# First attention, first half: the order of the mix table, the projections and the scores, and who adds up the last rotated heads

## The chip, the cores and the metric

The kernel runs on the 8 cores of one Trainium2 chip. Each core computes one of the 8 samples and exchanges nothing with the others. The time is that of the slowest core, in device microseconds (us). Engines: PE (TensorE, with its weight loads PEld), DVE (VectorE), ACT (ScalarE), POOL (GpSimd), and SP (SyncE), which here issues DMAs only.

## The reference, cut to what matters

A sample has 256 tokens of 128 channels. It runs through two layers, each with a modulated norm, an attention and experts. The change lies in the first attention: 16 heads of 64 dimensions, whose scores are mixed across heads by a small MLP before the softmax.

```
qkv = h @ w_qkv                                  # q, k, v of 16 heads
q, k = q * cos + rotate_half(q) * sin, the same for k
scores = q @ k.T / 8
kerple = -softplus(log_p) * log1p(softplus(log_a) * |i - j|)
refined = gelu([scores, kerple] @ w1 + b1) @ w2 + b2       # over the heads
weights = softmax(causal(scores + kerple + refined));  out = (weights @ v) @ w_o
```

## The kernel before

All engines' programs are written out by hand, in order, and tied together by semaphores (`wait_ge`, `then_inc`); no planner reorders anything. An engine that waits holds up everything behind it in its own program.

The 256 tokens are two halves of 128. The 16 heads are four quads of four heads (`QUADS`). For each half and quad these steps follow one another:

- **Projection** (`pe_project`, L454): PE multiplies the quad's query and key weights with the half's activations into one of two PSUM banks (`proj_ps`, taken in turn). Each is 8 matmul instructions in the trace. It waits until the bank is free: `rope_parts` counts the quads that DVE has read.
- **Products** (`dve_rope`, L467): one DVE instruction multiplies the bank with the cosines and the sines into one of two buffers (`parts`), once the rotation that used that buffer has been added up (`rope_done`).
- **Sums** (`pool_rope`, L475 and L476): two POOL instructions add the products into `qk`.
- **Scores** (`pe_score`, L499): PE multiplies queries with keys. For half 0 all four quads use the same four PSUM banks, so a quad's scores wait until ACT has copied out those of the quad before (`s_act`).
- **Copy** (`act_scores`, L517): one ACT instruction writes the scores to SBUF.

PE's order in half 0 is: projections of quads 0, 1, 2; scores of quad 0; projection 3; scores 1; projection 0 of half 1; scores 2; projection 1 of half 1; scores 3; five matmuls on a spare tile (`keep_warm`, L138); then the first transposes (L564) of the head-mixing MLP.

In DVE's order the rotation's products stand between two tables of the distance term: the mix table (`dve_mix_table`, L406) behind the products of quad 0, and the add table (`dve_add_table`, L409 and L412) behind the products of quad 1 of half 1. Both scale what ACT has computed (L366, two instructions). Behind the add table comes `dve_tb` (L579), which copies the MLP's first transposed scores, and the MLP's first matmul (`pe_hidden`, L592) waits for it.

SP waits for the mix table (`tabs`), then issues six DMAs (`sp_windows`, L430) that lay windows of that table into the MLP's input, and behind them the loads of the value weights and of small tensors of the experts. `pe_hidden` waits for the windows (`mix_laid`) at three of its steps.

Of the kernel before, what the change touches and what calls it, by code (L numbers as in the profile page):

```python
# [7 lines left out]
ALU = mybir.AluOpType  # L8
# [20 lines left out]
QUADS = H0 // 4  # L29
# [60 lines left out]
def tokens(h):  # L90
    return slice(P * h, P * h + P)


def since(eng, sem, value):
    if value > 0:
        eng.wait_ge(sem, value)


class Kit:


    def __init__(self, nc, ctx):
        self.nc, self.ctx, self.d = nc, ctx, {}
# [4 lines left out]
    def sem(self, name):  # L108
        return self.ctx.enter_context(self.nc.semaphore(name))
# [189 lines left out]
class Attention0:  # L299
# [3 lines left out]
    def __init__(self, k, norms):  # L303
        self.k, self.norms = k, norms
        sem = k.sem

        self.w_v = k.sb("w_v_o", [P, H0 * D0])
        self.w_o = self.w_v.rearrange("p (c n) -> p c n", c=PAIRS)
        self.rope = k.sb("rope0", [P, HALVES, 2, P])
        self.mlp_w = k.sb("mlp_w", [P, 2 * P + P // 2])  # L310
        self.w1a, self.w1b, self.w2 = self.mlp_w[:, 0:P], self.mlp_w[:, P:2 * P], self.mlp_w[:, 2 * P:]
        self.cols = k.head_cols
        self.soft = k.sb("softplus", [P, 3, 2])
        self.v = k.sb("v", [P, HALVES, H0 * D0])

        weights = Place(k.e1_flat)
        self.w_qk = weights.take([P, QUADS, 4, P])
        self.parts = weights.take([P, 2, 2, 4, P])
        self.ta, self.tb = weights.take([P, UCOLS]), weights.take([P, UCOLS])
        self.qk = k.qk_place.rearrange("p (n t) -> p n t", n=NQ)  # L320
        self.o = self.qk[:, 0:PAIRS, :]
        self.hid = k.sb("hidden", [P, 2, 2 * L])


        self.scores = k.score_place.rearrange("p (g h i) -> p g h i", h=H0, i=RUN)
        self.turned_probs = k.score_place.rearrange("p (b h t) -> p b h t", b=HALVES + 1, h=H0)
        self.probs = k.probs_place
        self.top, self.tot, self.inv, self.wait_cell = (
            k.sb(n, [P, UNITS]) for n in ("row_max", "row_sum", "inv_row_sum", "wait_cell"))
        self.add_tab, self.mix_tab = k.sb("kerple_bias_mask", [P, SPAN]), k.sb("kerple_shifted", [P, SPAN])  # L330
        self.dist = k.e0_place.take([P, 3, SPAN])
        self.columns = k.e0_place.take([P, SPAN])

        b = k.bank
        self.proj_ps = b[0:2]
        self.quad_ps = [k.banks[:, 4 * BANK * i:4 * BANK * (i + 1)].rearrange("p (n s) -> p n s", n=4) for i in range(2)]
        self.t_ps, self.hid_ps = (b[2], b[5], b[4]), b[6:8]

        self.tail_ps = (b[0:2], b[6:8])
        self.qk_loaded = [sem(f"a0_qk_loaded{i}") for i in range(QUADS)]  # L340
        self.rope_loaded0 = sem("a0_rope_loaded0")
        (self.rope_loaded1, self.dist_ready, self.mlp_loaded, self.v_loaded, self.o_loaded) = (
            sem(f"a0_{n}") for n in ("rope_loaded1", "dist_ready", "mlp_loaded", "v_loaded", "o_loaded"))
        (self.soft_step, self.lns, self.tab_scaled, self.tabs, self.zeroed) = (
            sem(f"a0_{n}") for n in ("soft_step", "lns", "tab_scaled", "tabs", "zeroed"))
        self.mix_laid = [sem(f"a0_mix_laid{i}") for i in range(len(self.WINDOWS))]
        (self.proj_done, self.rope_parts, self.rope_done, self.s_done, self.s_act, self.s_dve, self.v_done,
         self.v_out) = (sem(f"a0_{n}") for n in ("proj", "rope_parts", "rope", "s", "s_act", "s_dve", "v", "v_out"))
        (self.t_done, self.ta_out, self.tb_out, self.hid_done, self.gelu_done, self.logit_done, self.logit_out,
         self.shift_pool, self.shift_dve, self.summed) = (sem(f"a0_{n}") for n in (  # L350
             "t", "ta_out", "tb_out", "hid", "gelu", "logit", "logit_out", "shift_pool", "shift_dve", "summed"))
        (self.exp_done, self.inv_ready, self.probs_ready, self.pool_ready, self.turn_done, self.turn_even, self.turn_odd, self.pv_done, self.o_low,
         self.o_high, self.wo_done, self.x_done) = (sem(f"a0_{n}") for n in (
             "exp", "inv", "probs", "probs_pool", "turn", "turn_even", "turn_odd", "pv", "o_low", "o_high", "wo", "x"))
# [103 lines left out]
    def dve_rope(self, dve, h, g):  # L458

        at = QUADS * h + g  # L460
        if g == 0:
            dve.wait_ge((self.rope_loaded0, self.rope_loaded1)[h], 16)
        dve.wait_ge(self.proj_done, at + 1)
        since(dve, self.rope_done, at - 1)
        tables = self.rope[:, h].unsqueeze(2).broadcast_to([P, 2, 4, P])
        places = self.proj_ps[g % 2].rearrange("p (n t) -> p n t", n=4).unsqueeze(1).broadcast_to([P, 2, 4, P])
        dve.tensor_tensor(self.parts[:, g % 2], places, tables, ALU.mult).then_inc(self.rope_parts, 1)  # L467

    def pool_rope(self, pool, h, g):

        pool.wait_ge(self.rope_parts, QUADS * h + g + 1)
        low, high = slice(0, 4, 2), slice(1, 4, 2)
        by_cos, by_sin = self.parts[:, g % 2, 0], self.parts[:, g % 2, 1]
        turned = self.qk[:, 4 * g:4 * g + 4, tokens(h)]
        pool.tensor_tensor(turned[:, low], by_cos[:, low], by_sin[:, high], ALU.subtract)  # L475
        pool.tensor_tensor(turned[:, high], by_cos[:, high], by_sin[:, low], ALU.add).then_inc(self.rope_done, 1)  # L476

    def score_banks(self, h, g):

# [1 line left out]

    def pe_score(self, pe, h, g):

        pe.wait_ge(self.rope_done, QUADS * h + g + 1)
        if h == 0:
            since(pe, self.s_act, g)
        elif g == 0:
            pe.wait_ge(self.logit_out, sum(len(s) for s in STEPS[:STEPS_LOW - 2]))
            pe.wait_ge(self.rope_parts, HALVES * QUADS)
        elif g == 1:  # L490
            pe.wait_ge(self.logit_out, UPB)
        else:
            pe.wait_ge(self.s_act, QUADS + g - 1)
            pe.wait_ge(self.s_dve, g - 1)
        for kb in range(h + 1):
            for half in range(2):
                for hh in range(4):
                    r = slice(32 * hh, 32 * hh + 32)
                    mm = pe.matmul(self.score_banks(h, g)[:, hh, P * kb:P * kb + P], self.qk[r, 4 * g + 2 + half, tokens(kb)],  # L499
                                   self.qk[r, 4 * g + half, tokens(h)], start=(half == 0), stop=(half == 1),  # L500
                                   skip_group_check=True)
        mm.then_inc(self.s_done, 1)
# [939 lines left out]
def build(nc, k):  # L1442
# [19 lines left out]
    norms = [Norm(k, 0, [b[3]]), Norm(k, 1, [b[4], b[3], b[0]])]  # L1462
    setup, a0, e0, a1, e1 = Setup(k), Attention0(k, norms), Experts0(k, norms), Attention1(k, norms), Experts1(k)
# [3 lines left out]
    def hx(h):  # L1467
        return k.h[:, tokens(h)]
# [49 lines left out]
    def _(pool):  # L1518
# [8 lines left out]
        a0.pool_future(pool)  # L1527
        for h in range(HALVES):
            for g in range(QUADS):
                a0.pool_rope(pool, h, g)  # L1530
        for g in range(GROUPS // 2):
            a0.pool_shift(pool, g)
        for g in range(GROUPS // 2 + 1):
# [105 lines left out]
    def _(dve):  # L1639
# [17 lines left out]
        a0.dve_softplus(dve)  # L1657
        norms[1].dve_scale(dve, AT_A0, hx(1))
        norms[1].dve_modulate(dve, AT_A0, hx(1), 0, 0)
        a0.dve_rope(dve, 0, 0)  # L1660
        a0.dve_mix_table(dve)
        for g in range(1, QUADS):
            a0.dve_rope(dve, 0, g)
        a0.dve_rope(dve, 1, 0)
        a0.dve_rope(dve, 1, 1)
        a0.dve_add_table(dve)
# [23 lines left out]
        for n in range(STEPS_LOW, len(STEPS)):  # L1690
            at = n - STEPS_LOW
# [173 lines left out]
    def _(pe):  # L1865
# [14 lines left out]
        keep_warm(pe, k, 3)  # L1880
        for g in range(QUADS):
            a0.pe_project(pe, 0, g)
            if g == 2:

                pe.wait_ge(norms[1].steps, 4)
                pe.wait_ge(setup.copied, 1)
            if g >= 2:
                a0.pe_score(pe, 0, g - 2)
        for g in range(2):
            a0.pe_project(pe, 1, g)  # L1890
            a0.pe_score(pe, 0, QUADS - 2 + g)
# [18 lines left out]
        for n in range(STEPS_LOW, len(STEPS)):  # L1910
            at = n - STEPS_LOW
# [261 lines left out]
```

## Time and profile before

| | before |
|---|---|
| median of 3 runs | 239.15 us (238.16 to 241.88) |
| profiled execution, its own time | 240.63 us |
| its span on the slowest core (core 3) | 238.8 us |
| spans of the 8 cores | 235.9 to 238.8 us |
| PE busy in the span | 220.7 us (92%) |
| DVE, ACT, POOL busy | 69%, 47%, 31% |
| the chain that ended last: PE, DVE, ACT, POOL | 74%, 15%, 4%, 2% |
| mean granted TensorE clock, core 3 | 0.977 |

The span runs from the first to the last instruction of one core. A busy share is an average over the whole span; what a step costs is read from the stretch in which it lies. The chain is the work that ended last, followed back from the last instruction to whatever released it. Starts in the rows are microseconds from the start of the core's span.

### The profile page before, as it was taken

Reading aid. Unit: us, or ns where it says so; the run is one execution under the profiler, and the core shown is the slowest. Engines: PE = TensorE matmul, PEld = TensorE weight load, DVE = VectorE, ACT = ScalarE, POOL = GpSimd, SP = SyncE. Lnnn points to the kernel's source line nnn. Section 1 sums busy time; section 2 is a strip of 40 time slices with the busy share of each in tenths; the row PEclk is TensorE's granted clock in tenths of the full one; section 3 lists DMA queues with packets and bytes.
Section 4 is the critical chain, followed back from the end, with each engine's and each line's share of the span. In section 5 each row is a group of like instructions: output and inputs, shape, how many; then the busy total and the mean of one; then the engine's idle time right before and its main releaser. Section 6 shows DMA issues by size and latency. Waiting matters only on the chain.

```text
span 238.8 us, 5323 instructions; the slowest of 8 cores (235.9 to 238.8 us)
## 1 busy us (share of the span) xinstructions
PE 220.7 (92%) x1873; PEld 193.6 (81%) x1873; DVE 164.6 (69%) x649; ACT 113.3 (47%) x319; POOL 73.3 (31%) x115
## 2 busy tenths in 40 slices
PE   8998988897989977999999999979879999999995
PEld 7987946564877566999999977858769999999994
DVE  2387576459746699467886875977368776668874
ACT  6522233349514671212134753857534655555662
POOL 4578333003320624003000330244015424523540
PEclk9999999999999999999999999997999988899998
DMA  7879999400700089994000031000000000000000
GB/s 153 166 195 199 202 244 371 188 0 8 275 0 1 3 291 305 299 338 178 0 4 0 4 108 67 4 0 0 3 0 1 3 1 3 0 4 0 0 14 11
DMA packets 8361, 21.75 MB, mean 91 GB/s; under 512 B 1712, under 2 KB 6064, under 8 KB 7568
## 3 DMA queue, kind: packets, MB, share of 16 engines
q1 hardware_dynamic: 7616, 20.50, 29.3%
q10 hardware_dynamic: 720, 0.92, 1.7%
q8 instruction: 15, 0.25, 0.4%
q14 instruction: 10, 0.08, 0.1%
HBM read 18.41 MB, written 0.13 MB: 78 GB/s over the span
## 4 chain that ended last, share of the span: by engine, by line
PE 74%; DVE 15%; issue 4%; ACT 4%; POOL 2%; DVEq 0%
PE bank L1298 12%; PE bank L1324 12%; PE bank L821 8%; PE bank L592 7%; PE bank L608 4%; PE bank L138 4%; PE bank L853 3%; PE bank L454 3%; PE bank L499 3%; PE bank L727 2%; PE bank L564 2%; PE bank L1099 2%; DVE logits_probs L1015 2%; PE bank L1068 2%; PE bank L741 2%
## 5 line engine op out<-in xcount | busy, mean ns | idle before, releaser
L1308 ACT ACTIVATE scores<-bank,pars 128x128 f32<-128x128 f32 x128 | 36.4, 370 | 30.2 <-PE bank L1298 30.2
L1324 PE MATMUL bank<-e_w,scores 128*128 128x128 f32 x256 | 35.5, 285 | 1.8 <-DVE scores L1352 1.5
L1298 PE MATMUL bank<-scores,e_w 128*128 128x128 f32 x256 | 35.7, 285 | 0.0
L1324 PEld LDWEIGHTS bank<-e_w,scores 128*128 128x128 f32 x256 | 32.6, 200 | 2.4 <-issue 1.8
L1298 PEld LDWEIGHTS bank<-scores,e_w 128*128 128x128 f32 x256 | 32.3, 199 | 0.2 <-issue 0.2
L821 PE MATMUL bank<-qk,e_w 128*128 128x128 f32 (+1 forms) x192 | 26.0, 278 | 0.0
L821 PEld LDWEIGHTS bank<-qk,e_w 128*128 128x128 f32 (+1 forms) x192 | 22.9, 182 | 0.7 <-issue 0.3
L592 PE MATMUL bank<-e_w,mlp_w 128*128 128x256 f32 (+4 forms) x88 | 20.7, 357 | 2.9 <-DVE e_w L579 1.5
L830 ACT ACTIVATE rope_parts<-bank 128x256 f32<-128x256 f32 (+1 forms) x24 | 9.1, 379 | 26.9 <-PE bank L821 22.2
L574 ACT ACTIVATE e_w<-bank 64x256 f32<-64x256 f32 (+4 forms) x22 | 7.4, 337 | 28.2 <-PE bank L564 28.2
L592 PEld LDWEIGHTS bank<-e_w,mlp_w 128*128 128x128 f32 x88 | 14.1, 189 | 8.0 <-ACT e_w L574 5.4
L1025 ACT ACTIVATE logits_probs<-logits_probs 128x128 f32<-128x128 f32 (+1 forms) x32 | 14.2, 445 | 5.9 <-DVE logits_probs L1015 5.9
L1252 POOL TENSOR_SCALAR scores<-scores,pars 128x128 f32<-128x128 f32 x24 | 10.9, 459 | 19.8 <-DVE scores L1259 19.8
L138 PE MATMUL bank<-spare 128*128 128x128 f32 x80 | 15.9, 343 | 1.0 <-DVE spare L1640 1.0
L662 POOL TENSOR_TENSOR logits_probs<-logits_probs,inv_row_sum 128x256 f32<-128x256 f32 (+5 forms) x8 | 7.9, 993 | 26.7 <-DVE inv_row_sum L669 26.7
L1041 POOL TENSOR_SCALAR logits_probs<-logits_probs 128x128 f32<-128x128 f32 (+1 forms) x9 | 7.1, 794 | 28.7 <-DVE logits_probs L1049 28.7
L1352 DVE SCALAR_TENSOR_TENSOR scores<-bank,r_comb,scores 128x128 f32<-128x128 f32 x30 | 10.4, 347 | 7.6 <-PE bank L1324 7.0
L579 DVE COPY e_w<-bank 64x256 f32<-64x256 f32 (+4 forms) x22 | 8.3, 379 | 10.0 <-PE bank L564 9.7
L138 PEld LDWEIGHTS bank<-spare 128*128 128x128 f32 x80 | 13.6, 245 | 1.9 <-DVE spare L1640 1.0
L600 ACT ACTIVATE hidden<-bank,cols 128x512 f32<-128x512 f32 (+4 forms) x22 | 13.1, 595 | 1.4 <-PE bank L592 1.4
L608 PE MATMUL bank<-hidden,mlp_w 128*64 128x256 f32 (+4 forms) x88 | 12.6, 366 | 0.8 <-ACT hidden L600 0.8
L467 DVE TENSOR_TENSOR e_w<-bank,rope 128x1024 f32<-128x1024 f32 x8 | 9.8, 1224 | 4.8 <-PE bank L454 4.7
(177 smaller groups left out, 446.7 us busy)
## 6 DMA issues: line engine op xcount, KB each, us to landing
e_w<-in_e_w SPq DMA_DIRECT2D x4, 2048.0 KB, 19.4
e_w<-in_e_w SPq DMA_DIRECT2D x4, 960.0 KB, 12.3
e_w<-kerple_shifted SPq DMA_DIRECT2D x2, 1024.0 KB, 11.6
a_w<-in_a_w SPq DMA_DIRECT2D x1, 1041.0 KB, 7.8
e_w<-in_w_qk SPq DMA_DIRECT2D x4, 256.0 KB, 7.5
e_w<-in_b_rows SPq DMA_DIRECT2D x1, 1024.0 KB, 6.0
e_w<-kerple_shifted SPq DMA_DIRECT2D x2, 256.0 KB, 4.0
w_v_o<-in_w_v SPq DMA_DIRECT2D x1, 512.0 KB, 15.5
```

Of the source, the lines that this page charges most:

```text
L138: pe.matmul((k.spare_ps if bank is None else bank)[:, 0:P], k.spare, k.spare, start=True, stop=True)
L467: dve.tensor_tensor(self.parts[:, g % 2], places, tables, ALU.mult).then_inc(self.rope_parts, 1)
L592: mm = pe.matmul(side_by_side(self.hid_ps[n % 2][:, a * w:a * w + w], STEPS[n]), weights, step_columns(values, STEPS[n]), start=True, stop ...
L600: act.activation(self.hid[:, n % 2, 0:2 * w], self.hid_ps[n % 2][:, 0:2 * w], ACT.Gelu, bias=self.cols[:, 3:4])\
L608: mm = pe.matmul(self.step_ps(n)[64 * half:64 * half + 64, 0:w], self.w2, self.hid[:, n % 2, half * w:half * w + w], start=False, stop=Tru ...
L821: mm = pe.matmul(self.up_place(h, u)[:, j, a, :], self.w[:, e, c0:c0 + n], self.xe[:, e, :], start=True, stop=True)
L1025: op = act.activation(self.probs[:, at % self.SLOTS, cols], self.masked[:, at % self.MASKED, cols], ACT.Exp, scale=-1.0, bias=self.low[:, ...
L1252: return eng.tensor_scalar(self.xe[:, g % self.XS, :], src, self.par(l, e), self.par(l, E1 + e), ALU.mult, ALU.add)
L1298: mm = pe.matmul(self.h_ps[g % self.UPS][:, P * fc:P * fc + P], self.w[:, i // HALVES, e, P * fc:P * fc + P], self.xe[:, g % self.XS, :], ...
L1308: op = act.activation(self.hid[:, g % self.HS, fc, :], self.h_ps[g % self.UPS][:, P * fc:P * fc + P], ACT.Gelu, bias=self.par(i // HALVES, ...
L1324: mm = pe.matmul(self.y_ps[g % 2][:, 0:P], self.hid[:, g % self.HS, fc, :], self.w[:, i // HALVES, e, F1 + P * fc:F1 + P * fc + P], start= ...
L1352: dve.scalar_tensor_tensor(dst, y, comb, self.acc, ALU.mult, ALU.add).then_inc(self.tw_done, 1)
```

## The change

The mix table moves ahead of the products of quad 0 on DVE. On PE all four projections of half 0 stand ahead of its first scores. POOL leaves out the sums of half 0's quad 3 (heads 12 to 15); DVE does them, behind the products of that quad, and counts them on a semaphore of its own (`rope_done_dve`). The waits on `rope_done` count one fewer from there on (`by_pool`), and the scores of quad 3 and the products of half 1's quad 1, which reuse the buffer, wait for the new semaphore too.

```diff
     def dve_rope(self, dve, h, g):
...
-        since(dve, self.rope_done, at - 1)
+        since(dve, self.rope_done, self.by_pool(at - 1))
+        if at == self.ROPE_DVE + 2:
+            dve.wait_ge(self.rope_done_dve, 1)
...
+    ROPE_DVE = QUADS - 1
+    def by_pool(self, quads):
+        return quads - (quads > self.ROPE_DVE)
...
-        pool.tensor_tensor(turned[:, low], by_cos[:, low], by_sin[:, high], ALU.subtract)
-        pool.tensor_tensor(turned[:, high], by_cos[:, high], by_sin[:, low], ALU.add).then_inc(self.rope_done, 1)
+        eng.tensor_tensor(turned[:, low], by_cos[:, low], by_sin[:, high], ALU.subtract)
+        return eng.tensor_tensor(turned[:, high], by_cos[:, high], by_sin[:, low], ALU.add)
+    def pool_rope(self, pool, h, g):
+        self.rope_sum(pool, h, g).then_inc(self.rope_done, 1)
+    def dve_rope_sum(self, dve):
+        self.rope_sum(dve, 0, self.ROPE_DVE).then_inc(self.rope_done_dve, 1)
...
     def pe_score(self, pe, h, g):
-        pe.wait_ge(self.rope_done, QUADS * h + g + 1)
+        pe.wait_ge(self.rope_done, self.by_pool(QUADS * h + g + 1))
+        if h == 0 and g == self.ROPE_DVE:
+            pe.wait_ge(self.rope_done_dve, 1)
...
     # gpsimd
-                a0.pool_rope(pool, h, g)
+                if h > 0 or g != a0.ROPE_DVE:
+                    a0.pool_rope(pool, h, g)
...
     # vector
-        a0.dve_rope(dve, 0, 0)
         a0.dve_mix_table(dve)
-        for g in range(1, QUADS):
+        for g in range(QUADS):
             a0.dve_rope(dve, 0, g)
+        a0.dve_rope_sum(dve)
         a0.dve_rope(dve, 1, 0)
...
     # tensor
         for g in range(QUADS):
             a0.pe_project(pe, 0, g)
-            if g == 2:
-                pe.wait_ge(norms[1].steps, 4)
-                pe.wait_ge(setup.copied, 1)
-            if g >= 2:
-                a0.pe_score(pe, 0, g - 2)
+        pe.wait_ge(norms[1].steps, 4)
+        pe.wait_ge(setup.copied, 1)
+        a0.pe_score(pe, 0, 0)
+        a0.pe_score(pe, 0, 1)
         for g in range(2):
             a0.pe_project(pe, 1, g)
             a0.pe_score(pe, 0, QUADS - 2 + g)
```

## Rows read from the trace of the kernel before

**Rows 1.** Spans and granted clock of two of the eight cores.

```profile
core 0: 236.0 us, clock 0.986
core 3: 238.8 us, clock 0.977
```

**Rows 2.** Chain of waits, core 3, 9 to 25 us: start, duration, engine, output, line.

```profile
9.92 1.72 PE bank L454 x8
...
11.73 1.24 DVE e_w L467
...
13.04 0.89 POOL qk L475
13.93 0.69 POOL qk L476
...
14.76 0.73 PE bank L499 x16
15.49 1.09 PE bank L454 x8
16.58 0.66 PE bank L499 x16
...
18.98 1.10 PE bank L454 x8
...
20.11 1.23 DVE e_w L467
...
21.76 1.08 DVE kerple_bias_mask L412
...
22.87 0.31 DVE e_w L579
...
24.39 1.09 PE bank L454 x8
```

**Rows 3.** Timeline of DVE, core 3: start, duration, line, operation, shapes, count, [idle before].

```profile
12.88 0.47 DVE L406 TENSOR_SCALAR kerple_shifted<-kerple_shifted,softplus 128x504 f32<-128x504 f32 x1
13.37 2.58 DVE L467 TENSOR_TENSOR e_w<-bank,rope 128x1024 f32<-128x1024 f32 x2
16.62 1.22 DVE L467 TENSOR_TENSOR e_w<-bank,rope 128x1024 f32<-128x1024 f32 x1 [0.67 <-PE bank L454]
```

**Rows 4.** Timeline of PE, core 3, two groups with the idle time before them.

```profile
9.71 4.69 PE L454 MATMUL bank<-h,e_w 128*128 128x128 f32 x24
...
23.31 0.68 PE L592 MATMUL bank<-e_w,mlp_w 128*128 128x128 f32 x4 [0.91 <-DVE e_w L579]
```

**Rows 5.** Timeline of ACT, core 3: second distance table, first copy of scores.

```profile
10.06 0.70 ACT L366 ACTIVATE kerple_shifted<-e_w,softplus 128x504 f32<-128x504 f32 x1
...
15.55 0.60 ACT L517 ACTIVATE scores<-bank 128x512 f32<-128x512 f32 x1 [3.27 <-PE bank L499]
```

**Rows 6.** Timeline of POOL, core 3: sums of quads 1, 2 and, last, of half 1.

```profile
14.67 0.73 POOL L475 TENSOR_TENSOR qk<-e_w 128x256 f32<-128x256 f32 x1
...
16.73 0.72 POOL L476 TENSOR_TENSOR qk<-e_w 128x256 f32<-128x256 f32 x1
...
22.26 1.16 POOL L476 TENSOR_TENSOR qk<-e_w 128x256 f32<-128x256 f32 x1
```

**Rows 7.** Groups by line and form, DVE: busy us, mean ns of one.

```profile
L842 DVE SCALAR_TENSOR_TENSOR qk<-rope_parts,bank 128x256 f32<-128x256 f32 x16 | 6.7, 421 | 0.6
```

**Rows 8.** Timeline of SP, core 3: issues of the mix windows.

```profile
13.38 5.22 SPq L430 DMA_DIRECT2D e_w<-kerple_shifted  x6
```

**Rows 9.** Busy time by stretch, core 3: PE, PEld, DVE, ACT, POOL, granted clock, DMA share, GB/s.

```profile
10.00:13.00 3.00, 3.00 (x16) 3.00 (x15) 1.27 (x2) 2.25 (x4) 0.00 (x0) 1.00 0.72 162
13.00:16.00 3.00, 2.64 (x31) 2.32 (x31) 2.80 (x3) 0.45 (x1) 2.90 (x4) 1.00 0.54 147
```

**Rows 10.** Timelines of ACT, DVE and PE on core 0.

```profile
9.08 0.70 ACT L366 ACTIVATE kerple_shifted<-e_w,softplus 128x504 f32<-128x504 f32 x1
...
9.47 1.23 DVE L467 TENSOR_TENSOR e_w<-bank,rope 128x1024 f32<-128x1024 f32 x1 [0.47 <-PE bank L454]
...
12.50 0.73 PE L499 MATMUL bank<-qk 32*128 32x128 f32 x16 [0.53 <-POOL qk L476]
```

More of the change, by code:

```diff
@@ L346, in __init__ @@
         self.mix_laid = [sem(f"a0_mix_laid{i}") for i in range(len(self.WINDOWS))]
-        (self.proj_done, self.rope_parts, self.rope_done, self.s_done, self.s_act, self.s_dve, self.v_done,
-         self.v_out) = (sem(f"a0_{n}") for n in ("proj", "rope_parts", "rope", "s", "s_act", "s_dve", "v", "v_out"))
+        (self.proj_done, self.rope_parts, self.rope_done, self.rope_done_dve, self.s_done, self.s_act, self.s_dve, self.v_done,
+         self.v_out) = (sem(f"a0_{n}") for n in ("proj", "rope_parts", "rope", "rope_dve", "s", "s_act", "s_dve", "v", "v_out"))
         (self.t_done, self.ta_out, self.tb_out, self.hid_done, self.gelu_done, self.logit_done, self.logit_out,
@@ L467, in dve_rope, with rope_sum @@
         dve.tensor_tensor(self.parts[:, g % 2], places, tables, ALU.mult).then_inc(self.rope_parts, 1)
-    def pool_rope(self, pool, h, g):
-        pool.wait_ge(self.rope_parts, QUADS * h + g + 1)
+    ROPE_DVE = QUADS - 1
+    def by_pool(self, quads):
+        return quads - (quads > self.ROPE_DVE)
+    def rope_sum(self, eng, h, g):
+        eng.wait_ge(self.rope_parts, QUADS * h + g + 1)
         low, high = slice(0, 4, 2), slice(1, 4, 2)
```

## The prediction

> **What bounds the kernel now.** I read the spans of the cores first: core 3 is the slowest and 2.8 us behind core 0 [rows 1], so core 3 is the one whose path counts. Then the chain of waits, in the stretch that the change touches [rows 2]. The reader should see three things in it. Up to 14.76 us the path goes from the first projection through DVE's products and POOL's sums to the first scores. From 14.76 to 20.08 us it is PE alone: scores 0, projection 3, scores 1, two more pairs of the same two pieces, with no idle time between them; that is four scores less the last one and three projections, 5.3 us of pure PE work. From 20.11 us it is DVE: the products of half 1's quad 1, the add table, the copy for the MLP, and only then PE again at 23.31. Behind it I looked for a wait on a DMA down to the end of the span and found none named, so a delay at 23.31 us should travel to the end, and a gain too.
>
> Then the timelines of the engines, for what the chain hides. DVE sits idle until the first projection ends and starts the mix table only behind the first products [rows 3]. ACT has that table ready at 10.06 + 0.70 = 10.76 us [rows 5], 1 us before the first products at 11.73 [rows 2].
>
> **The mix table ahead of the products.** One DVE instruction of 0.47 us moves from 12.88 to about 10.87 us and ends at 11.34, in front of products that start at 11.73: on core 3 it costs nothing, its cover being DVE's wait for projection 0. What it frees is small. Products 1 started at 13.37, 0.02 us behind the table [rows 3], but projection 1 could not have been done much sooner: projection 0 ends at 11.64, and at its pace of 1.72 us [rows 2] the next ends at 13.36. So I take products 1 at 13.37 as before; the other bound, if projection 1 were long done, is 12.95 + 0.02, which is 0.4 us earlier. The first POOL sum took 0.89 us beside the mix table and 0.73 us later [rows 2, 6]; without that neighbour quad 0 is added up near 14.45 instead of 14.62. SP's six issues start near 11.4 instead of 13.38 us [rows 8], and the loads queued behind them on SP come 2 us sooner too. No one in the stretch waits for any of them, so I put nothing down for that.
>
> **All projections ahead of the scores.** Projection 3 needs its bank, that is, products 1 done: 13.37 + 1.22 = 14.59 us. A DVE end reaches PE 0.13 us later (22.87 + 0.31 = 23.18, and PE starts at 23.31) [rows 2, 4]. So it starts at 14.72, where scores 0 started at 14.76: the projection does not fill an idle stretch, it takes the scores' place. The new order from there, with the durations of [rows 2]:
>
> - projection 3, 1.09: 14.72 to 15.81
> - scores 0, 0.73: to 16.54 (quad 0's sums, 14.45, are long there)
> - a gap. Scores 1 use the same banks and wait for ACT's copy. ACT starts 0.06 us behind the scores' end (15.49 to 15.55) and takes 0.60 [rows 2, 5]; with 0.13 back to PE that is 0.79: to 17.33. Before, projection 3 stood in this gap
> - scores 1, 0.66: to 17.99; projection 0 of half 1, 1.09: to 19.08; scores 2, 0.66: to 19.74; projection 1 of half 1, 1.10: to 20.84
>
> Before, that projection ended at 18.98 + 1.10 = 20.08 us. The path moves by **+0.76 us**. In general, the order loses the gap of 0.79 less what projection 3 gains over the old start of scores 0. That lead is 0.04 us here. It can hardly pass 0.5: from the end of products 0, scores 0 came 0.09 + 0.89 + 0.69 + 0.14 = 1.81 us later [rows 2], and products 1 alone take 1.22 plus 0.13. So the change costs at least 0.79 - 0.46 = 0.3 us wherever the rest holds.
>
> **Sums of quad 3 on DVE.** Two instructions of 128x256. No row has this exact form; the nearest takes 0.42 us [rows 7], so 0.85 us for both. The low bound is nothing on the path; the high bound is 2 x 1.16 = 2.3 us, if they stretch as a POOL sum did beside the add table [rows 6]. Where they lie: products 2 run from 14.73 as before; products 3 wait for projection 3 (15.81) and for POOL's sums of quad 1 (14.67 + 0.73 + 0.73, about 16.09), so they run 16.2 to 17.4 instead of 16.62 to 17.84 [rows 3], and the sums end near 18.3. Behind them on DVE wait the products of half 1's quad 0, whose projection ends at 19.08: slack 0.8 us. Scores 3 come at 20.84: slack 2.5 us. POOL loses 1.45 us of work that was on no path. So this part costs and gives nothing; a cover of 0.8 us stands on DVE.
>
> **From there on.** Products of half 1's quad 1 at 20.87 instead of 20.11, add table, copy, first MLP matmul at 24.07 instead of 23.31: +0.76. ACT's last copy (about 21.6 to 22.2), the spare matmuls and the first transposes end near 23.1, when DVE is still in the add table (to about 23.6), so PE's side is not what ends last. The loads that SP issues later wait on PE steps and shift along.
>
> **The clock.** A group of 8 matmul instructions of one projection took 1.72 us at 9.92 and 1.09 us at 15.49 [rows 2], though the granted clock shows 1.00, its full level of 2.4 GHz, for both stretches [rows 9]; the step between the two paces lies near 13 us and the new gap of 0.79 us behind it. An idle time of 0.91 us ahead of 23.31 [rows 4] left the projection at 24.39 at 1.09 us, so I charge the gap its length and no clock.
> [...]
>
> **The sum.** Mix table 0, order of the projections +0.76, sums 0: span 238.8 + 0.76, near 239.6. The profiled execution took 240.63 us, 1.8 more than its span; with the same surround it would be 241.4. It stood 1.5 us above the median of the runs, 239.15, so on that scale I predict 239.15 + 0.76 = **239.9 us**.
>
> **The rivals.**
> - *The mix table waits for ScalarE on a core whose clock steps up early.* On core 0 ACT ends that table at 9.78, while the first products started at 9.47 [rows 10]. Now they wait: 9.78 + 0.1 + 0.47 = 10.35, products 0 and 1 end at 12.8, projection 3 starts at 12.93 against 12.50 for scores 0 before: +0.43 + 0.79 = +1.2 us. It counts if the slowest core of a run is of this kind: 240.4 us. Against it: core 0 is 2.8 us ahead [rows 1]. Chance 0.12.
> - *VectorE becomes the bound.* Sums stretched to 2.3 us end at 19.7, 0.6 us past projection 0 of half 1; products then end near 20.95 and quad 1's start 0.1 us late on top: 240.1 us. Against: nothing two-input runs beside them for that long. Chance 0.07.
> - *A small gain.* Products 1 start at 12.97 and a later MLP step was held by the windows, which now land 2 us sooner: +0.3 less up to 0.6: about 238.9 us. For: POOL and DVE are both relieved. Against: PE starts 0.13 us behind DVE's copy, not behind a DMA. Chance 0.08.
> - *Slower by over 2%.* The new gap drops PE to the slow pace, and it stays there as long as it did at the start, about 12 us (1.04 to 13 us in this trace): 12 x (1 - 1.09/1.72) = 4.4 us, with 0.76 a time of 244.3. It decides only if a gap of 0.8 us at this place is enough, which the 0.91 us further on was not. Chance 0.03.
> - *Faster by over 2%* needs 4.8 us from a stretch in which PE has 0.36 us of idle time; only a clock step that comes 4 us earlier in the slowest core could do it. Chance 0.02.
>
> **How the numbers follow.** The forecast, +0.3 to +0.9 us, keeps 0.68. The costs reach from -0.3 to +1.2 us. The three runs before lie from 1.0 below to 2.7 above their median, so the range takes in -0.3 - 0.6 on the low side and +1.2 + 0.9 on the high side: 238.2 to 242.0. Two per cent, 4.8 us, is about what a measurement of this kernel can tell from no change. Within it lie the forecast and the first three rivals, 0.95; faster 0.02, slower 0.03.
>
> **What would show it.** In the changed kernel's chain: projection 3 directly behind the first three, scores 0 about 1 us later than before on the slowest core, an idle PE of 0.7 to 0.8 us between scores 0 and 1 that ACT's L517 ends, then no idle time to the end of half 1's second projection. DVE: L406 in the idle time before the first products, the two sums of about 0.42 us each with idle time behind them. The first L592 should start about 0.8 us later, counted from the first products. Wrong would be: no idle time between scores 0 and 1; products of half 1 that wait for the sums; a matmul group of 1.7 us behind the gap; or a first L592 that waits for a DMA.

## The result, and the profile after

The changed kernel takes **243.42 us** (median) against 239.48 us of the kernel before, timed side by side; the ratio is 1.0143 [1.0111, 1.0175]. That median is of all six executions, three of which were in a slower state; the other three have a median of 242.98 us, every ratio here is of fast executions alone, and one trace, that of the kernel with the value weights later, is of a slow one. So the change makes the kernel slower by 1.4%, some 3.4 us. The prediction had 239.9 us and a range that ended at 242.0: the sign was right, the size was not.

In the code of after, lines from 467 on have moved: products are L469 (L467 before), sums L483 and L484 (L475, L476), scores L515 (L499), their copy L533 (L517), transposes L580 (L564), the MLP's first matmul L608 (L592), its copy on DVE L595 (L579), the logits L638 (L622).

Spans and clocks of four cores, after:

```profile
core 0: 239.3 us, clock 0.986
...
core 3: 241.2 us, clock 0.986
...
core 5: 241.5 us, clock 0.986
core 6: 234.7 us, clock 0.999
```

Cores 3 and 5 end last. Core 5 is the fair one to compare: before, it had a span of 238.0 us and started the same stretch as late as core 3. First the chain of waits where the order was changed (start, duration, what), core 5:

```profile
14.72 1.13 PE bank L454 x8
15.85 0.70 PE bank L515 x16
...
16.57 0.60 ACT scores L533
...
17.31 0.73 PE bank L515 x16
18.04 1.09 PE bank L454 x8
19.12 0.66 PE bank L515 x16
19.78 1.10 PE bank L454 x8
...
20.91 1.23 DVE e_w L469
...
22.56 1.08 DVE kerple_bias_mask L412
...
24.12 0.68 PE bank L608 x4
```

This is [rows 2] in the new order. Projection 3 stands where scores 0 stood, PE then waits for ACT's copy, and the MLP's first matmul comes at 24.12 instead of 23.31 us [rows 4]. DVE's timeline on the same core (start, duration, line, operation, shapes, count, idle time before):

```profile
10.77 0.48 DVE L406 TENSOR_SCALAR kerple_shifted<-kerple_shifted,softplus 128x504 f32<-128x504 f32 x1 [0.81 <-ACT kerple_shifted L366]
...
17.42 0.42 DVE L483 TENSOR_TENSOR qk<-e_w 128x256 f32<-128x256 f32 x1
17.76 0.42 DVE L484 TENSOR_TENSOR qk<-e_w 128x256 f32<-128x256 f32 x1
19.22 1.23 DVE L469 TENSOR_TENSOR e_w<-bank,rope 128x1024 f32<-128x1024 f32 x1 [1.04 <-issue]
...
31.61 0.19 DVE L638 CUSTOM_DVE_ANT_0 logits_probs<-bank,kerple_bias_mask 128x32 f32<-128x32 f32 x1 [0.37 <-issue]
```

The mix table sits in idle time, and so do the two sums. The last row is new: among the first four logits DVE stands still for 0.37 us and waits for nothing that the profile shows. It does so on all eight cores after, and on none before.

The larger part comes later. PE in the scores of half 1, core 5, after:

```profile
41.22 1.61 PE L515 MATMUL bank<-qk 32*128 32x128 f32 x46 [0.76 <-DVE row_max L638]
44.56 3.14 PE L515 MATMUL bank<-qk 32*128 32x128 f32 x50 [1.73 <-issue]
```

The same view of the kernel before, core 5:

```profile
39.97 3.24 PE L499 MATMUL bank<-qk 32*128 32x128 f32 x96 [0.76 <-DVE row_max L622]
```

Before, 96 matmuls run in one piece of 3.24 us. After, PE stops behind the 46th for 1.73 us, and the 50 that follow take 3.14 us where 1.7 would do. Busy time by stretch, core 5, after (PE, PEld, DVE, ACT, POOL, granted clock, DMA share, GB/s), tells why those 50 are slow:

```profile
41.20:42.80 1.60, 1.58 (x46) 1.44 (x47) 0.35 (x1) 0.35 (x1) 0.99 (x1) 1.00 1.01 385
42.80:44.50 1.70, 0.03 (x2) 0.00 (x0) 0.34 (x1) 0.25 (x1) 0.00 (x0) 0.98 0.92 380
44.50:47.80 3.30, 3.24 (x51) 3.02 (x51) 0.76 (x2) 0.66 (x2) 0.00 (x0) 0.50 0.09 33
```

Behind the stop the granted clock is 0.50, that is 1.2 instead of 2.4 GHz. And the DMA share is at 0.9 to 1.0 up to the moment at which PE goes on.

The lag of after behind before, for the same instruction on core 5 (starts, us), puts it together:

| instruction | before | after | lag |
|---|---|---|---|
| scores 0 of half 0 | 14.74 | 15.78 | +1.04 |
| first matmul of the MLP | 23.30 | 24.12 | +0.82 |
| transposes behind the first logits | 30.61 | 31.85 | +1.24 |
| second matmul behind the scores of half 1 (L531, now L547) | 43.67 | 48.25 | +4.58 |
| transposes of a later stage (L1068, now L1084) | 167.08 | 170.93 | +3.85 |
| end of the span | 238.0 | 241.5 | +3.5 |

So: +0.8 as forecast at the MLP's first matmul, +0.4 from DVE's pause, +1.7 from PE's stop, +1.6 behind it (nearly all of it the clock), then 0.7 us given back near 165 us and 0.35 later. What gives back near 165 us is a stretch at half clock that every kernel here has on most cores; on core 5 it is shorter after. Busy time by stretch, core 5, before and then after, the sixth figure is the clock:

```profile
157.00:171.00 14.00, 11.60 (x90) 9.29 (x89) 8.16 (x42) 8.36 (x23) 4.44 (x7) 0.76 0.00 0
```

```profile
157.00:171.00 14.00, 11.60 (x89) 9.12 (x88) 11.96 (x63) 8.52 (x27) 6.64 (x10) 0.88 0.00 0
```

**What PE waits for.** The page of after lists, among the DMA queues (packets, MB, share of 16 engines):

```profile
q8 instruction: 15, 0.25, 0.4%
```

Fifteen packets of 16 KB. I read them as loads of PE's program: PE has by far the longest (1,873 matmuls and as many weight loads), and it is PE that stops at them. (q14, below, is another queue of this kind, with packets of 8 KB.) The Trainium skill, page "Runtime: NRT & Kernel Launch", section "Instruction fetch mechanics", says that instructions are refilled in blocks of 16 KiB, 256 to a block, over a DMA queue of the engine's own, and that the cost of crossing a block is mostly hidden. Size and number agree (by that page's 256 to a block, an estimate, 3,746 instructions are 14.6 blocks); "hidden" holds for before, but not for after. The instruction queues of core 5 after, from 27 to 42 us, where q8 has no packet, and then from 42 to 43.2 us:

```profile
q14 instruction: 1, 0.01, 0.3%
```

```profile
q8 instruction: 1, 0.02, 4.7%
```

The kernel before has that packet ten us sooner (core 5, 28 to 34 us):

```profile
q8 instruction: 1, 0.02, 1.4%
```

It is the second of the fifteen. After, it starts at 42.1, 0.7 us ahead of PE's stop, and ends at 43.0 us, inside it; PE goes on 1.5 us behind its end. The same holds in the traces of all 13 kernels of this document (104 cores): on the 13 cores that stop behind the 46th matmul (one of them, with the sums on DVE and the old order, by 0.1 us only), the packet ends at most 1.4 us before PE gets there, and PE goes on 1.1 to 1.5 us behind the packet's end; on the 91 others it ends 2.5 us or more ahead, and PE does not stop. The eight cores of after, by the start of the first packet:

| core | first packet | second packet | PE's stop |
|---|---|---|---|
| 7, 1, 6, 4 | 20.3 to 22.5 | 29.4 to 31.3 | none |
| 2 | 23.2 | 34.7 | none |
| 0 | 23.6 | 40.1 | 1.44 us |
| 3 | 26.0 | 41.8 | 1.44 us |
| 5 | 25.5 | 42.1 | 1.73 us |

In this table a first load from 23 us on goes with a late second one; and a second load that has not started by about 31 us meets the four loads of the experts' weights (3.8 MB, issued from 28 to 30 us on), the last of which land at 43 to 46 us. That is the theory: **the change makes PE's instruction loads late, and PE runs dry.** The rivals: the new order of PE or the mix table costs this by itself; or the sums on DVE do.

### The profile page after: what moved, and what is told of

Same layout as the page of the kernel before. It is cut to its first block, busy times and chain, and to the rows that moved or that the text cites. A ratio compares the mean times of both kernels' runs of the same rounds, so it can differ in the third digit from the quotient of the medians.

```text
span 241.5 us, 5323 instructions; the slowest of 8 cores (234.7 to 241.5 us)
## 1 busy us (share of the span) xinstructions
PE 219.6 (91%) x1873; PEld 191.8 (79%) x1873; DVE 165.6 (69%) x651; ACT 113.4 (47%) x319; POOL 71.7 (30%) x113
## 4 chain that ended last, share of the span: by engine, by line
PE 73%; DVE 15%; issue 5%; ACT 4%; POOL 1%; DVEq 0%
PE bank L1314 11%; PE bank L1340 11%; PE bank L837 8%; PE bank L608 6%; PE bank L624 4%; PE bank L454 4%; PE bank L515 3%; PE bank L869 3%; PE bank L138 3%; PE bank L743 2%; PE bank L580 2%; PE bank L1115 2%; DVE logits_probs L1031 2%; PE bank L757 1%; PE bank L1084 1%
## 5 line engine op out<-in xcount | busy, mean ns | idle before, releaser
L1340 PE MATMUL bank<-e_w,scores 128*128 128x128 f32 x256 | 33.9, 276 | 1.8 <-DVE scores L1368 1.5
L1314 PE MATMUL bank<-scores,e_w 128*128 128x128 f32 x256 | 34.3, 278 | 0.0
L1340 PEld LDWEIGHTS bank<-e_w,scores 128*128 128x128 f32 x256 | 31.1, 192 | 2.4 <-issue 1.8
L1314 PEld LDWEIGHTS bank<-scores,e_w 128*128 128x128 f32 x256 | 31.1, 192 | 0.2 <-issue 0.2
L608 PE MATMUL bank<-e_w,mlp_w 128*128 128x256 f32 (+4 forms) x88 | 20.7, 357 | 2.9 <-DVE e_w L595 1.5
L590 ACT ACTIVATE e_w<-bank 64x256 f32<-64x256 f32 (+4 forms) x22 | 7.4, 338 | 28.7 <-PE bank L580 28.7
L608 PEld LDWEIGHTS bank<-e_w,mlp_w 128*128 128x128 f32 x88 | 14.1, 189 | 8.0 <-ACT e_w L590 5.4
L138 PE MATMUL bank<-spare 128*128 128x128 f32 x80 | 15.1, 330 | 1.0 <-DVE spare L1657 1.0
L1057 POOL TENSOR_SCALAR logits_probs<-logits_probs 128x128 f32<-128x128 f32 (+1 forms) x9 | 7.1, 793 | 28.7 <-DVE logits_probs L1065 28.7
L595 DVE COPY e_w<-bank 64x256 f32<-64x256 f32 (+4 forms) x22 | 8.3, 379 | 10.1 <-PE bank L580 9.8
L138 PEld LDWEIGHTS bank<-spare 128*128 128x128 f32 x80 | 12.8, 232 | 1.9 <-DVE spare L1657 1.0
L264 POOL TENSOR_TENSOR r_exps<-euler,r_shifted 128x4 f32<-128x4 f32 (+1 forms) x10 | 12.5, 1250 | 0.8
## 6 DMA issues: line engine op xcount, KB each, us to landing
w_v_o<-in_w_v SPq DMA_DIRECT2D x1, 512.0 KB, 14.6
```

The source lines that it names most:

```text
L138: pe.matmul((k.spare_ps if bank is None else bank)[:, 0:P], k.spare, k.spare, start=True, stop=True)
L264: pool.tensor_tensor(self.exps[:, b, :], self.k.euler[:, 0:self.E], self.shifted[:, b, :], ALU.pow)\
L608: mm = pe.matmul(side_by_side(self.hid_ps[n % 2][:, a * w:a * w + w], STEPS[n]), weights, step_columns(values, STEPS[n]), start=True, stop ...
L1314: mm = pe.matmul(self.h_ps[g % self.UPS][:, P * fc:P * fc + P], self.w[:, i // HALVES, e, P * fc:P * fc + P], self.xe[:, g % self.XS, :], ...
L1340: mm = pe.matmul(self.y_ps[g % 2][:, 0:P], self.hid[:, g % self.HS, fc, :], self.w[:, i // HALVES, e, F1 + P * fc:F1 + P * fc + P], start= ...
```

## The experiments

**The experts' weights later.** One wait is added to after on SP, so that these loads come at 36 to 38 us:

```diff
         sp.wait_ge(a0.tabs, 2)
+        sp.wait_ge(a0.hid_done, STEPS_LOW)
         for i in range(E0 // 2):
```

> The changed kernel with one more wait on SP: the four loads of the first experts' weights are issued only when the MLP's first six steps of half 0 are done. Theory 1 (PE runs out of instructions in the scores of half 1 because its instruction load waits behind these transfers): no idle time of 1.4 to 1.7 us inside those scores on any core, no half clock behind it, and what is left over the kernel before is the 0.8 us of the new order and 0.4 us of a DVE stall: ratio 1.003 to 1.006, near 240.6 us. Theory 2 (the stall belongs to the new order of PE's program, whatever the DMAs do): the stall stays, ratio 1.013 to 1.015, near 243 us.

Measured: 240.22 us, 1.0017 [0.9998, 1.0036], less than the 1.003 to 1.006 expected. The stop is gone on all cores. PE and, below, DVE on core 4, which starts this stretch as late as core 5 after:

```profile
41.21 3.24 PE L515 MATMUL bank<-qk 32*128 32x128 f32 x96 [0.76 <-DVE row_max L638]
```

```profile
31.60 0.19 DVE L638 CUSTOM_DVE_ANT_0 logits_probs<-bank,kerple_bias_mask 128x32 f32<-128x32 f32 x1 [0.37 <-issue]
```

DVE's pause stays, PE's stop and the half clock behind it are gone, and with them 1.26 of the 1.43 per cent, 3.0 us. On core 4 the second load still starts as late as 39.3 us, and that is just early enough. The busy share of the DMA engines on that core (tenths, 40 slices from 30 to 39 us) shows that it waited behind nothing for over 6 us:

```profile
DMA  9996842101000000000000000000000000000000
```

The same is seen on four more cores of this run: the engines carry no data in the 3 us before a second load that starts at 36.2 to 36.8 us. So the experts' weights are not what makes the second load late; it comes late by itself on the five cores whose first load started at 23 us or later. What the weights add is the last piece: 42.1 us on core 5 after against 39.3 here is some 3 us (an estimate from two cores that start this stretch alike), and those decide.

The hold alone, in the kernel before, gains nothing:

> The kernel before with the experts' weights held until the first half's steps of the head-mixing MLP are done (36 instead of 27 to 29 us), nothing else. It tells how much of the small price of the changed kernel with the same hold (ratio 1.0017, where 0.8 us of new order and 0.4 us of DVE's pause alone would be 1.005) is a gain of the hold itself. Theory (the kernel before already escapes the late instruction load, so the hold has nothing to cure): 0.999 to 1.001, and the changed kernel's 1.2 us are given back elsewhere. Rival (the hold itself frees the DMA queues or spares PE something): 0.995 to 0.998, no PE idle time of 1 us in the scores of half 1 in either case.

Measured: 1.0018 [0.9989, 1.0047]. So the 3 us are the cure of a fault that the kernel before does not have.

**The mix table alone** (before, with the mix table ahead of the products):

```diff
-        a0.dve_rope(dve, 0, 0)
         a0.dve_mix_table(dve)
-        for g in range(1, QUADS):
+        for g in range(QUADS):
             a0.dve_rope(dve, 0, g)
```

> The kernel before with the mix table ahead of the first products, and nothing else. It brings the six window loads and the loads behind them forward by 0.6 to 2 us. Theory 1a (the earlier loads delay PE's instruction loads): the second 16 KB instruction load starts at 40 us or later on some cores, PE stalls there, ratio 1.008 to 1.013. Theory 1b (PE's own delay decides, not the earlier loads): no stall, ratio 1.000 to 1.002.

Measured: 1.0014 [0.9979, 1.005], no stop, second loads at 29.9 to 32.0 us. The earlier windows alone don't do it.

**The order of PE alone** (before, with all projections ahead of the scores):

```diff
             a0.pe_project(pe, 0, g)
-            if g == 2:
...
+        a0.pe_score(pe, 0, 0)
+        a0.pe_score(pe, 0, 1)
```

> The kernel before with all four projections ahead of the scores, and nothing else: the windows are issued as late as before, DVE's program is unchanged. The first MLP matmul comes 0.7 to 0.8 us later, counted from the first products, by every theory. Theory 1a: nothing more, ratio 1.003. Theory 1b or theory 2: PE stalls in the scores of half 1 on some cores, ratio 1.010 to 1.013. No DVE stall of 0.4 us in the first logits.

Measured: 241.55 us, 1.0084 [1.0038, 1.013], between the two forecasts; its executions spread widely (eight of ten from 240.5 to 243.2 us), and the traced one, 243.1 us, lies near the upper end. PE on core 6, with a second load at 42.0 us:

```profile
41.11 1.61 PE L499 MATMUL bank<-qk 32*128 32x128 f32 x46 [0.76 <-DVE row_max L622]
44.44 1.72 PE L499 MATMUL bank<-qk 32*128 32x128 f32 x50 [1.71 <-issue]
```

The same stop, at the same matmul, without the mix table's move and without the sums; two more cores (second load at 40.7 us) have a small one. The clock stayed up behind it here: 50 matmuls took 1.72 us. DVE has no pause. So the order is the part that costs, and it does so with the windows issued as late as before (at 13.7 us on core 6). Whether all of the change costs more than the order alone (1.0143 against 1.0084) can't be told: the intervals overlap.

**The sums alone** (after, with the old order of PE and of the mix table):

> The changed kernel with the old order on PE and the mix table back behind the first products: only the sums of quad 3 stay on DVE. Theory 3 (DVE pays some 0.4 us at a fixed place of its program counted in instructions, and two more instructions ahead bring that place from a wait to the chain of the first logits): a DVE idle time of 0.36 us inside the first four logits on all cores, +0.4 us, ratio 1.001 to 1.003; the sums themselves cost nothing. If the stall came from something else in the change: ratio 1.000 and no such idle time.

Measured: 239.64 us, 0.998 [0.9959, 1.0001], not the 1.001 to 1.003 expected. No stop, but DVE's pause is there on all cores: the pause comes with the sums, and it can't be seen in the time.

**The value weights later** (after, SP):

```diff
+        sp.wait_ge(a0.hid_done, 1)
         sp.dma_start(a0.w_v, d["w_v"]).then_inc(a0.v_loaded, 16)
```

> The changed kernel, in which SP issues the loads of the value weights and of the two small expert tensors only when the MLP's first step is done (some 26 us instead of 15 to 17); the experts' weights are loaded as early as in the changed kernel. Theory A (the root is PE's first 16 KB instruction load, which waits behind these transfers; when it lands too late, the second one starts late as well): the first load starts below 20 us, the second at 29 to 32 us on every core, no idle time inside the scores of half 1; ratio 1.002 to 1.005. Theory B (only the experts' weights in front of the second load matter): the first load may come sooner, but the second still starts at 35 to 42 us on some cores and PE still idles 1.4 us or more there; ratio 1.010 to 1.014.

Measured: 1.0129 [1.0079, 1.018]. In this trace the theory that the value weights delay the first load failed: it still starts at 23.5 to 26.5 us on six cores, and all six stop, for 0.34 to 2.26 us. PE on core 5:

```profile
44.53 3.15 PE L515 MATMUL bank<-qk 32*128 32x128 f32 x50 [1.42 <-issue]
```

The windows, the last two of which land at 23 to 25 and at 29 to 32 us, are still under way then. With both holds:

> The changed kernel with both groups of loads late: value weights behind the MLP's first step, experts' weights behind its sixth. Theory A: both instruction loads start within 2 us of PE's asking, first near 16 to 19 us, second near 28 to 31 us; no idle time in the scores of half 1, the same time as with either group late: ratio 1.002 to 1.005. Theory B: the same time, but the first load's start without influence. If what is left over the kernel before comes to 1.2 us counted from the first products (0.8 of the order and 0.4 of DVE's pause), the account is complete.

Measured: 1.0044 [1.0017, 1.0071], no stop on any core, second loads at 28.7 to 31.7 us; no better than the hold of the experts' weights alone. The first load starts at 18.2 to 22.3 us here. Up to 28 us this kernel and the one with the value weights alone held run the same program, so its start also differs from execution to execution, and one trace of each does not settle what the value weights do to it.

**The largest windows later, the experts' weights as in after** (SP):

```diff
+        sp.wait_ge(a0.proj_done, QUADS + 1)
         a0.sp_windows(sp, 2)
```

> The kernel after, with one wait more on SP: the third and largest pair of mix windows, and the value weights and small tensors behind it, start once the first projection of half 1 is done (about 18 to 19 us) instead of right behind the first two pairs (from 11.3 us). The experts' weights start about when they did (30 us). What is left ahead of PE's first instruction load, which PE asks for at 16 to 19 us, is then little. Theory C (the first load's delay behind the earlier windows decides, since PE asks for the second about 6.5 us later when the first lands late, and then finds the experts' weights ahead of it): the first load lands before 22 us on all or nearly all cores, the second starts at 28 to 34 us although the experts' weights are not moved, PE has no idle time of 1 us or more in the scores of half 1; ratio to the kernel before 1.000 to 1.006. Rival D (the first load is not what decides; only the experts' weights are): the first load lands earlier, the second still starts at 39 to 43 us on three or more cores, PE idles 1.4 to 1.7 us there, ratio 1.010 to 1.017. If the held windows become a wait of their own, the step of the head-mixing MLP that needs them first shows it as a wait on a DMA.

Measured: 241.05 us, 1.009 [1.0055, 1.0124]. The first load starts at 16.8 to 19.7 us on all eight cores, the second at 31.2 to 34.4 us, and no core stops, though the experts' weights are issued at 28.5 to 30.4 us. PE and the DMA queues from 34 to 36.2 us on core 6, the late one:

```profile
41.21 3.24 PE L515 MATMUL bank<-qk 32*128 32x128 f32 x96 [0.76 <-DVE row_max L638]
```

```profile
q8 instruction: 1, 0.02, 4.5%
```

In this execution the mechanism is as the theory said: an early first load is enough. The time is not: 1.009 lies above the 1.000 to 1.006 expected. The profiled run (240.29 us, no wait on the windows) was the quickest of six, and what the others lose isn't shown.

**DVE's pause.** After, it lies in front of DVE's instruction number 59 (counting from 0 all that the trace has, waits of its sequencer included), on all cores. Before, number 59 is the copy L579, which waits 0.48 us for PE anyway. Four tiny instructions that do nothing, at the start of the kernel before, move another one to that place:

```diff
+        for n in range(4):
+            dve.memset(k.score_place[:, n:n + 1], 0.0)
```

> The kernel before with four tiny writes of zero more on DVE at its start, in the time in which it waits for the input. Theory 3 (a pause at a fixed place of DVE's program, counted in instructions, some 59 instructions with a profile row into it): the pause of 0.36 us falls into the first four logits on every core, on the chain, 0.3 to 0.4 us: ratio 1.001 to 1.002, seen in the trace rather than in the time. If the pause belongs to the sums of quad 3: no pause, ratio 1.000.

Measured: 1.003 [0.9996, 1.0064]. DVE, core 5:

```profile
30.65 0.08 DVE L622 DVE_READ_ACCUMULATOR2_ANT row_max<- 128x1 f32 x1 [0.27 <-issue]
```

With none of the change, the pause is there, on all eight cores (0.27 to 0.28 us), in front of the instruction that is now number 59. Eleven such instructions, in after with the late experts' weights and in the kernel with the sums alone, move it to a wait for PE:

> The changed kernel with the experts' weights loaded late (as in the run before it) and eleven tiny writes of zero more on DVE at its start. Theory 3: the pause moves eleven instructions forward, to where DVE waits for PE anyway, and the idle time of 0.37 us in the first logits is gone on every core; against the run with late loads alone -0.3 to -0.4 us, ratio 0.999 to 1.002. If the pause belongs to the sums of quad 3 or to the logits: it stays.

> The kernel before with the sums of heads 12 to 15 on DVE only (old order of PE and of the mix table), and 11 tiny DVE instructions at the start that do nothing, so that DVE's 59th instruction is one that waits for PE anyway. If DVE's pause of 0.37 us is tied to the place in its instruction stream, it is gone from the first four logits on all cores, and the time is that of the kernel with the sums alone less up to 0.4 us: ratio 0.995 to 0.999. If the pause comes with the change itself, it stays: 0.997 to 1.000. That kernel is also the candidate for a version that beats both.

Measured: 1.0033 [1.0012, 1.0054] and 1.0009 [0.9985, 1.0034]. The pause is gone on all cores of both, and neither is quicker than its fellow with the pause (1.0017, 0.998), though both were expected to be. So the pause is a matter of the place in the program, as expected, and its 0.37 us can't be told in the total. No version was found that beats the kernel before.

## Why the prediction was right or wrong

- **The order of the projections, +0.76.** Right on the late core: +0.82 at the first matmul of the MLP, with each piece at its forecast length: scores 0 at 15.85 (forecast 15.81), the gap, which ACT's copy ends, scores 1 at 17.31 (17.33), the second projection's end at 20.88 (20.84).
- **The mix table, 0.** Right where ACT is early. On core 0 it is the first rival, and to the size. DVE after, core 0:

```profile
9.95 0.48 DVE L406 TENSOR_SCALAR kerple_shifted<-kerple_shifted,softplus 128x504 f32<-128x504 f32 x1 [0.81 <-ACT kerple_shifted L366]
10.35 2.35 DVE L469 TENSOR_TENSOR e_w<-bank,rope 128x1024 f32<-128x1024 f32 x2
```

  The products start at 10.35, as that rival worked out, instead of 9.47 [rows 10], and the first matmul of the MLP comes 1.2 us later. But the slowest cores were the late ones, as the prediction said.
- **The sums, 0.** Right on duration (0.42 each) and on the cover (1.04 us of idle time behind them). They added two instructions to DVE's program, and this was not counted: the pause of 0.37 us lands on the path.
- **"I put nothing down for that"**: the windows, and the loads queued behind them on SP, 2 us sooner. Nothing shows this to be wrong by itself. Moved alone they cost nothing that can be told (1.0014, no stop), and with the order alone, where they are not moved, the first load on the three late cores starts at 25.5 to 25.9 us, as on cores 3 and 5 after (26.0 and 25.5). The DMA share from 13 to 16 us did rise, from 0.54 [rows 9] to 0.97 on core 5 after:

```profile
13.00:16.00 3.00, 2.80 (x24) 2.48 (x27) 2.43 (x2) 0.00 (x0) 2.77 (x4) 1.00 0.97 223
```

  But from 16 to 28 us, the stretch in which the first load falls, the engines are full in both kernels (1.00 before, 1.06 after, core 5). What the prediction left out is who else uses those queues: PE's own instruction load.
- **"From there on" everything shifts by +0.76.** This is the step that failed: PE stops for 1.73 us at 42.8 us, over 24 us behind the last instruction that was moved, and loses some 1.4 us more at the half clock behind the stop. The prediction looked for waits on a DMA down the chain, found none, and took it that a delay travels to the end as it is. An instruction load stands in no chain: it shows as "issue", or not at all while it is hidden. Its margin could be read from before: on core 3 the second load starts at 37.0 and ends at 38.1 us, 3.5 us before PE reaches the end of the 46th matmul; where that lead is 1.4 us or less, PE stops.
- **The clock, nothing.** Right for the gap that was priced: behind 0.81 us of idle time, projections run at 1.09 us. But the gap of 1.73 us, which wasn't foreseen, was followed by half clock on core 5, while core 0 after (1.44 us idle) and core 6 with the new order alone (1.71 us) kept the full clock. The Trainium skill, page "TensorE: Matmul & The Clock Gate", section "Why this matters for your kernels", advises against idle gaps of PE between bursts of matmuls because the clock can fall behind them; the gaps that it warns of are longer than any of these, so here the clock fell earlier than it says.
- **The range and the signs.** The lower end, 238.2, is counted from the old median and the upper end, 242.0, from the forecast; from the old median the upper end would be 241.25. The 243 us lie above both. None of the prediction's own signs of being wrong came up: all of them lie in the first 25 us, and the larger loss comes behind 42 us.

What each part is worth: the order alone 1.0084, all of it 1.0143, and with the stop cured 1.0017 to 1.0044 in three kernels, 0.4 to 1.1 us (1.009 in the fourth, with the windows held); the forecast of +0.76 lies there. That agreement is partly luck: on core 4 with late experts' weights the lag behind core 5 before is some +1.2 us up to 162 us and 0.2 us at the end, as the half clock near 165 us is shorter there too.

**Open:** why a late first load makes the second so late, even when the DMA queues are empty. Traces show when a load's packet starts, not when PE asks for it. Nor is it shown why the order of PE matters for the first load; on late cores PE's program stands some 0.8 us later at that point, when the value weights are already being loaded, but with these held back six cores still had a late first load in one trace and none in another.

## What to carry to other kernels

Bulk loads compete with the engine's own program, which comes over the same DMA engines: before a load or an engine's order is moved, list the packets of the "instruction" queues with their starts and ends, and see how much margin the busiest engine has. When PE stands idle for "issue" between two equal matmuls, look there first; delaying a bulk load that isn't needed yet (here by 8 us, at no cost that could be told) is the cheap cure. An instruction added to DVE's program moved every later one, and with that the instruction at which DVE pauses.

## What the runs showed of the hardware

- Where a 16 KB packet of PE's program ended less than 1.4 us before PE reached the end of the 46th of the same 96 matmuls, or behind it, PE stopped there, for up to 1.73 us after (2.26 us with the value weights later); PE went on 1.1 to 1.5 us behind the packet's end.
- The second of these packets started at 36 to 39 us on five cores although the DMA engines had carried no data for 3 us (experts' weights later).
- DVE paused 0.27 to 0.37 us at a fixed place in its program, with two different instructions standing there.
- An idle time of 1.4 to 1.7 us sometimes halved the granted clock behind it (cores 3 and 5 after) and sometimes did not (core 0 after).
